# DLRM tower on one core: the first two hot tables as a pair, and another order of Gram gangs and layers

**Trace summary.** How to read it: one execution, slowest core, us unless ns; L and a number is a source line. 1 busy time by engine, 2 the same in 40 slices (tenths; PEclk the granted TensorE clock), 3 DMA queues, 4 the chain that set the end, 5 groups by cost and what they waited for, 6 DMA issues and landing times.

```text
span 107.4 us, 3591 instructions
## 1 busy us (share of the span) xinstructions
PE 100.9 (94%) x1568; PEld 88.5 (82%) x1568; DVE 65.6 (61%) x135; ACT 40.8 (38%) x69; POOL 59.4 (55%) x63
## 2 busy tenths in 40 slices
PE   4969997999999999999999999897999999999992
PEld 4956766888888889998998999796989979998890
DVE  1089999999999999995347211822155572132442
ACT  5059947958919909997112103010100001100000
POOL 3377787777777787787777777777760000000000
PEclk9999999999999999999999999999999999999999
DMA  2899999882854995111211643652142200052000
GB/s 29 251 369 382 388 398 383 260 299 76 276 212 89 430 391 174 34 47 49 55 55 49 218 117 76 206 130 56 50 153 91 67 0 6 6 171 67 0 0 1
DMA packets 8241, 16.41 MB, mean 153 GB/s; under 512 B 4257, under 2 KB 4513, under 8 KB 7970
## 3 DMA queue, kind: packets, MB, share of 16 engines
q1 hardware_dynamic: 5776, 11.48, 30.5%
q0 software_dynamic: 1792, 3.67, 11.9%
q10 hardware_dynamic: 658, 1.03, 2.9%
HBM read 14.41 MB, written 1.77 MB: 151 GB/s over the span
## 4 chain that ended last, share of the span: by engine, by line
PE 79%; DVE 11%; DMA 5%; issue 2%; ACT 1%; SPq 0%; ACTq 0%
PE gram L637 16%; PE acc L615 11%; PE acc L617 10%; PE acc L667 8%; PE turned L615 7%; PE acc L678 7%; PE turned L617 7%; DMA table<-in_hot 5%; DVE one_hot L359 4%; DVE table_lo L378 4%; PE acc L648 3%; PE gram L598 3%; PE turned L598 2%; PE acc L684 2%; PE turned L667 1%
## 5 line engine op out<-in xcount | busy, mean ns | idle before, releaser
L342 POOL DMA_INDIRECT rows<-in_tbl,ids_i x56 | 58.6, 1046 | 19.9 <-issue 16.4
L366 DVE TENSOR_SCALAR one_hot<-ids_bc,row_of 128x512 fp32r<-128x512 int16 (+1 forms) x49 | 28.4, 610 | 5.0 <-PE turned L617 3.6
L615 PE MATMUL turned<-one_hot,table_hi 128*128 128x512 f32 (+1 forms) x64 | 21.4, 352 | 0.9 <-ACT table_hi L514 0.8
L615 PE MATMUL acc<-one_hot,table_hi 128*128 128x512 f32 (+1 forms) x64 | 21.1, 348 | 0.0
L617 PE MATMUL acc<-one_hot,table_lo 128*128 128x512 f32 (+1 forms) x64 | 20.5, 339 | 0.5 <-DVE table_lo L378 0.5
L617 PE MATMUL turned<-one_hot,table_lo 128*128 128x512 f32 (+1 forms) x64 | 20.6, 339 | 0.0
L637 PE MATMUL gram<-vecs_t 128*27 128x27 f32 x1024 | 17.7, 228 | 0.9 <-issue 0.8
L637 PEld LDWEIGHTS gram<-vecs_t 128*27 128x27 f32 x1024 | 15.8, 150 | 3.0 <-issue 1.1
L568 ACT ACTIVATE gram_s<-gram 128x216 f32<-128x216 f32 x8 | 2.8, 352 | 37.6 <-PE gram L637 36.9
L378 DVE TENSOR_TENSOR table_lo<-table,table_hi 128x512 fp32r<-128x512 f32 (+1 forms) x26 | 16.4, 640 | 0.2 <-ACT table_hi L509 0.2
L426 DVE TENSOR_SCALAR h<-acc,vec 128x128 f32<-128x128 f32 x20 | 7.0, 352 | 12.7 <-PE acc L667 8.1
(11 more groups left out here) (41 smaller groups left out, 85.2 us busy)
## 6 DMA issues: line engine op xcount, KB each, us to landing
table<-in_hot SPq DMA_DIRECT2D x11, 512.0 KB, 5.2
w<-in_W_top SPq DMA_DIRECT2D x1, 1280.0 KB, 6.7
ids_bc<-in_hot_ids SPq DMA_DIRECT2D x1, 1024.0 KB, 7.8
rows<-in_tbl,ids_i POOLq DMA_INDIRECT x56, 4.0
scratch<-gram_s SPq DMA_DIRECT2D x8, 108.0 KB, 2.3
scratch<-gram_s ACTq DMA_DIRECT2D x8, 108.0 KB, 2.6
pairs<-scratch SPq DMA_DIRECT2D x4, 156.0 KB
table<-in_hot SPq DMA_DIRECT2D x2, 256.0 KB, 5.3
```

The source lines that it names most:

```text
L342: pool.indirect_dma_start(rows[:, t % RINGS, COLD.index(f), :], None, tables[f], bass.IndirectOffsetOnAxis(ap=ids_i[:, t, f:f + 1].bitcast ...
L366: nc.vector.tensor_scalar(two_of_hots(2 * p, c, h), ids_bc[:, 2 * p:2 * p + 2, hot_samples(h)], row_of[:, c:c + 1], None, ALU.is_equal).th ...
L615: nc.tensor.matmul(hot_bank(s, h), table_hi[:, s % SPLITS, c, :], picked, start=(c == 0), stop=False)
```

**Old kernel.**

| what | us |
|---|---|
| median of 3 runs (108.19 to 108.77) | 108.74 |
| the profiled execution's own time | 109.18 |
| its span in the profile | 107.4 |
| TensorE busy in the span | 100.9 (94%) |
| VectorE busy | 65.6 (61%) |
| ScalarE busy | 40.8 (38%) |
| GpSimd busy | 59.4 (55%) |

**Reference program.**

```python
e = jnp.stack([tbl_0[ids[:, 0]], ..., tbl_25[ids[:, 25]]], axis=1)
combined = jnp.concatenate([dense[:, None, :], e], axis=1)          # 512 x 27 x 128
interactions = jnp.einsum('bnd,bmd->bnm', combined, combined)
z = jnp.concatenate([dense, interactions[:, triu_i, triu_j]], axis=1)
h = jnp.concatenate([z, dense], axis=1)
h = jnp.maximum(h @ W_top1 + b_top1, 0.0)                          # 607 -> 512
h = jnp.maximum(h @ W_top2 + b_top2, 0.0)                          # 512 -> 256
y = h @ W_top3                                                     # 256 -> 1
```

**Change tried.** Tables 0 and 1 are loaded in halves by turns, rounded in halves by turns, and their one-hots are made for both at once, as those of all later pairs were. Of this first pair ScalarE makes two chunks' one-hots (6 and 7) instead of one, VectorE six; the low parts of both tables are made in four pieces each. In the list, four picks stand ahead of two gangs (two picks ahead of one gang before) for Gram 0 and 1. A first-layer piece of tile 0 moves in between the turns of tile 2, and the four gangs of Gram 2 have one layer piece between each two. At the end a first-layer piece of tile 3 moves ahead of the third layer of tile 2.

```diff
-    picks = [(s, c, None) for s in (0, 1) for c in range(C)]
-    picks += [(2 * p + i, c, None) for p in range(1, WHOLE) for c in range(C) for i in (0, 1)]
+    picks = [(2 * p + i, c, None) for p in range(WHOLE) for c in range(C) for i in (0, 1)]
...
-    PARTS = [4] + [2] * (S - 1)
-    lows = [(s, i) for s in (0, 1) for i in range(PARTS[s])]
+    PARTS = [4, 4] + [2] * (S - 2)
+    lows = [(s, i) for i in range(4) for s in (0, 1)]
...
-    LOW_BEHIND = {p: (0, 1, 3, 4) for p in range(1, WHOLE - 1)}
+    LOW_BEHIND = {0: (0, 0, 2, 2, 3, 4, 5, 5)}
+    LOW_BEHIND.update({p: (0, 1, 3, 4) for p in range(1, WHOLE - 1)})
...
-    IDS_FIRST = (1, 2, 4, S)
+    IDS_FIRST = (2, 4, S)
...
-        for k in range(2 * GANGS):
-            work += [("pick", k // GANGS, 2 * (k % GANGS)), ("pick", k // GANGS, 2 * (k % GANGS) + 1), ("gram", k // GANGS, k % GANGS)]
-        work += [("turn", 2, 0), ("turn", 2, 1), ("turn", 2, 2), ("one", 0, 0), ("turn", 2, 3), ("one", 0, 1)]
-        work += [("gram", 2, 0), ("gram", 2, 1), ("one", 0, 2), ("gram", 2, 2), ("one", 0, 3), ("gram", 2, 3)]
-        work += [("two", 0, 0), ("two", 0, 1), ("turn", 3, 0), ("three", 0, 0)] + one(1)
+        for k in range(0, 2 * GANGS, 2):
+            work += [("pick", k // GANGS, 2 * (k % GANGS) + n) for n in range(4)]
+            work += [("gram", k // GANGS, k % GANGS), ("gram", k // GANGS, k % GANGS + 1)]
+        work += [("turn", 2, 0), ("turn", 2, 1), ("one", 0, 0), ("turn", 2, 2), ("one", 0, 1), ("turn", 2, 3), ("one", 0, 2)]
+        work += [("gram", 2, 0), ("one", 0, 3), ("gram", 2, 1), ("two", 0, 0), ("gram", 2, 2), ("two", 0, 1), ("gram", 2, 3)]
+        work += [("turn", 3, 0), ("three", 0, 0)] + one(1)
...
-        work += [("dense", T - 1, o) for o in range(O1)] + rest(2) + one(3) + rest(3)
+        work += [("dense", T - 1, o) for o in range(O1)] + rest(2)[:2] + one(3)[:1] + rest(2)[2:] + one(3)[1:] + rest(3)
...
-            sp.dma_start(table[:, 0, 0:half, :], hot_tables[:, 0:half, :]).then_inc(half_landed, 16)
-            sp.dma_start(table[:, 0, half:C, :], hot_tables[:, half:C, :]).then_inc(table_landed[0], 16)
-            load_hot_ids(sp, 1)
-            for s in range(1, S):
+            for s in (0, 1):
+                sp.dma_start(table[:, s, 0:half, :], hot_tables[:, s * C:s * C + half, :]).then_inc(half_landed[s], 16)
+            for s in (0, 1):
+                sp.dma_start(table[:, s, half:C, :], hot_tables[:, s * C + half:s * C + C, :]).then_inc(table_landed[s], 16)
+            for s in range(2, S):
...
-            ids_there(0)
-            for c in range(3):
-                one_hot_made(0, c)
-            for i in range(PARTS[0]):
-                low_part(0, i)
-            for c in range(3, C - 1):
-                one_hot_made(0, c)
-            ids_there(1)
-            for c in range(C - 1):
-                one_hot_made(1, c)
-                if c in (1, 4):
-                    low_part(1, c // 4)
-            ahead = iter(lows[PARTS[0] + PARTS[1]:])
-            for p, h in [(p, None) for p in range(1, WHOLE)] + [(p, 0) for p in range(WHOLE, PAIRS)]:
+            ahead = iter(lows)
+            for p, h in [(p, None) for p in range(WHOLE)] + [(p, 0) for p in range(WHOLE, PAIRS)]:
                 ids_there(2 * p)
                 for c in range(C - 1):
-                    one_hots_made(p, c, h)
-                    if c in LOW_BEHIND[p]:
+                    if (2 * p, c, h) in made_at:
+                        one_hots_made(p, c, h)
+                    for _ in range(LOW_BEHIND[p].count(c)):
                         low_part(*next(ahead))
...
-            act.wait_ge(half_landed, 16)
-            nc.scalar.activation(table_hi[:, 0, 0:half, :], table[:, 0, 0:half, :], ACT.Copy).then_inc(hi_ready, 1)
-            act.wait_ge(table_landed[0], 16)
-            nc.scalar.activation(table_hi[:, 0, half:C, :], table[:, 0, half:C, :],
-                                 ACT.Copy).then_inc(hi_ready, 1)
+            for s in (0, 1):
+                act.wait_ge(half_landed[s], 16)
+                nc.scalar.activation(table_hi[:, s, 0:half, :], table[:, s, 0:half, :], ACT.Copy).then_inc(hi_ready, 1)
+            for s in (0, 1):
+                act.wait_ge(table_landed[s], 16)
+                nc.scalar.activation(table_hi[:, s, half:C, :], table[:, s, half:C, :], ACT.Copy).then_inc(hi_ready, 1)
+            squared(0, c=C - 2)
+            hot_last(0, c=C - 2)
+            high_part(2)
             squared(0)
             hot_last(0)
-            high_part(1)
-            squared(1)
-            hot_last(1)
-            high_part(2)
-            keep_hot(0)
             high_part(3)
             squared(2)
+            keep_hot(0)
+            keep_hot(1)
```

More of the change, by code:

```diff
@@ L69, in dlrm_tower @@
     halved = [(p, h) for h in (0, 1) for p in range(WHOLE, PAIRS)]
-    picks = [(s, c, None) for s in (0, 1) for c in range(C)]
-    picks += [(2 * p + i, c, None) for p in range(1, WHOLE) for c in range(C) for i in (0, 1)]
+    picks = [(2 * p + i, c, None) for p in range(WHOLE) for c in range(C) for i in (0, 1)]
     picks += [(2 * p + i, c, h) for p, h in halved for c in range(C) for i in (0, 1)]
     used_at = {u: n + 1 for n, u in enumerate(picks)}
-    made = [(s, c, None) for s in (0, 1) for c in range(C - 1)]
-    made += [(2 * p, c, None) for p in range(1, WHOLE) for c in range(C - 1)]
-    made += [(2 * p, c, h) for p, h in halved for c in range(C - 1)]
+    in_rounds = [(2 * p, None) for p in range(WHOLE)] + [(2 * p, h) for p, h in halved]
+    made = [(s, c, h) for s, h in in_rounds for c in range(C - (1 if s else 2))]
     made_at = {u: n + 1 for n, u in enumerate(made)}
-    rounds = [(0, None), (1, None)] + [(2 * p, None) for p in range(1, WHOLE)] + [(2 * p, h) for p, h in halved]
-    round_at = {u: n + 1 for n, u in enumerate(rounds)}
+    by_act = [(s, c, h) for s, h in in_rounds for c in range(C - (1 if s else 2), C)]
+    act_at = {u: n + 1 for n, u in enumerate(by_act)}
     kept = [(s, None) for s in range(2 * WHOLE)] + [(2 * p + i, h) for p, h in halved for i in (0, 1)]
@@ L146, in dlrm_tower @@
         table_landed = [sem(f"table_landed{s}") for s in range(S)]
-        half_landed = sem("half_landed")
+        half_landed = [sem(f"half_landed{s}") for s in range(2)]
         dense_landed = sem("dense_landed")
@@ L309, in _ @@
                 if s == 2:
+                    load_hot_ids(sp, 1)
+                if s == 3:
                     load_hot_ids(sp, 2)
-                if s == 3:
-                    load_hot_ids(sp, 3)
                 if s == 5:
@@ L356, in ids_there @@
                     dve.wait_ge(hot_ids_landed[(0, *IDS_FIRST).index(s)], 16)
-            def one_hot_made(s, c):
-                nc.vector.tensor_scalar(one_of_hots(s, c, None), ids_bc[:, s, :], row_of[:, c:c + 1], None,
-                                        ALU.is_equal).then_inc(hot_dve, 1)
             def one_hots_made(p, c, h):
-                s, was = place_before(2 * p, h)
-                dve.wait_ge(hot_used, max(used_at[s, c, was], used_at[s + 1, c, was]))
+                if p:
+                    s, was = place_before(2 * p, h)
+                    dve.wait_ge(hot_used, used_at[s + 1, c, was])
                 nc.vector.tensor_scalar(two_of_hots(2 * p, c, h), ids_bc[:, 2 * p:2 * p + 2, hot_samples(h)], row_of[:, c:c + 1],
@@ L369, in low_part @@
             def low_part(s, i):
-                if s == 0:
-                    dve.wait_ge(hi_ready, i * HALVES // PARTS[0] + 1)
+                if s < 2:
+                    dve.wait_ge(hi_ready, i * HALVES // PARTS[s] * 2 + s + 1)
                 elif i == 0:
-                    dve.wait_ge(hi_ready, s + HALVES)
+                    dve.wait_ge(hi_ready, s + 3)
                     if s >= SPLITS:
@@ L459, in _, with squared @@
             act.wait_ge(tried, 1)
-            def squared(s, h=None):
-                n = round_at[s, h]
-                count = 1 if s < 2 else 2
+            def squared(s, h=None, c=C - 1):
+                n = act_at[s, c, h]
                 if n == 1:
@@ L471, in squared, with hot_last @@
                     act.wait_ge(hot_act, n - 1)
[L472 to L485, removed]
+                nc.scalar.activation(square[:, :, hot_columns(s, h)], ids_bc[:, s:s + 2, hot_samples(h)],
+                                     ACT.Square, scale=-1.0, bias=row_of[:, c:c + 1]).then_inc(hot_square, 1)
+            def hot_last(s, h=None, c=C - 1):
+                act.wait_ge(hot_square, act_at[s, c, h])
+                if s:
+                    then, was = place_before(s, h)
+                    act.wait_ge(hot_used, used_at[then + 1, c, was])
+                nc.scalar.activation(two_of_hots(s, c, h), square[:, :, hot_columns(s, h)], ACT.Relu,
                                      scale=-1.0, bias=1.0).then_inc(hot_act, 1)
@@ L533, in _ @@
                     keep_hot(2 * p - 2)
-                keep_hot(2 * p - 1)
```

(9 more changed lines are left out.)

**Outcome.** The kernel now needs 1.6% less time.

The kernel after takes 107.14 us (median of four runs; 106.87 to 107.33) beside 108.75 for the kernel before: ratio 0.9844, 95% interval 0.9803 to 0.9885, or 1.6 us less. The span went from 107.4 to 105.5 us. The change lies in TensorE's order and gaps, so starts on TensorE are the measure. Each column is one execution; that of the last is the slowest of its four (112.05 us), and its stops are read for their places more than for their sizes.

What follows compares the result with a forecast made beforehand. TensorE, busy for 94% of the span, was taken to bound the kernel. Gains of 0.4, 0.8, 0.9 and 0.3 us made 2.4, of which about 1.9 was kept: 106.8 us predicted, from 105.9 to 108.2.

Steps and rivals of the forecast that it cites:

- four gains: TensorE's gaps removed: opening 0.4 us, gangs of Gram 0 and 1 0.8, Gram 2 0.9, end 0.3; 2.4 in all.
- some loss: Of 2.4 us about 1.9 kept: pairs may land late, one fetch wait may return in a Gram laid out two by two.
- Gangs of Gram 0 and 1: First table product after each gang takes 0.32 us, later ones 0.12; four of eight returns go away: 0.8 us.
- The feared stop of 0.8 us: Each of four doubled gangs of Gram 0 and 1 stops 0.8 us: about 109.5 us; chance of slower 0.11.
- Tile 2: Gram 2: covering the 0.3 us copy wait and removing a 0.8 us stop, less one 0.2 us return: 0.9 us.
- Opening: First tables' one-hots and low parts: VectorE saves about 1.3 us but waits longer for ids and rounding; 0.4 us on TensorE.
- End: Before tile 2's third layer, tile 3's first-layer piece fills VectorE's 0.36 us wait if its pairs have landed: 0.3 us.
- a guess in the forecast: Gram 2's 0.8 us stop at the end of two gangs in a row comes from the supply of instructions.

Runs made afterwards that it cites:

- that of the last: The kernel before in its own order, with 16 small products added behind TensorE's warm-up: 111.24 us, ratio 1.0186 (1.0097 to 1.0276).

**Why the prediction was right.**

The forecast was 106.8 us with a range of 105.9 to 108.2, by four gains and some loss; the kernel took 107.14, a ratio of 0.9844 (0.9803 to 0.9885). **The main cause is that TensorE, busy for 94% of the span, lost fewer gaps in two places of its order:** the work between Gram 1 and tile 3's transposes went from 13.26 to 11.76 us, since a layer piece covers a wait for VectorE's copy and the gangs of Gram 2 no longer use up TensorE's instructions two at a time; and the stretch of Gram 0 and 1 went from 17.68 to 16.69 us, since TensorE changes from table products to gangs four times and not eight. With the new order of tile 2 alone the kernel took 107.47 us (ratio 0.9864, 0.9796 to 0.9931); with the gangs two by two alone, 107.79 (0.9943, 0.9901 to 0.9984).

That the total came out so close is in part luck. Two gains were 0.8 us larger together than forecast, two others fell short by about as much, 0.8 us came back where 0.5 was allowed for, and 0.32 of the 1.9 us by which the span shrank is an earlier first table product, whose start varies that much by itself.

- **Gangs of Gram 0 and 1: right, 0.8 us forecast, 0.99 in the stretch.** The forecast took 0.20 us off for each of four returns from a gang to table products. One gang and the two picks behind it took 2.18 us from start to start (50.05 to 65.28, seven of them), two gangs and four picks 4.05 (50.54 to 54.59): 0.3 us for each return that went away, a little more than the 0.20 that the first slow product shows. Two of the four doubled gangs took 2.2 us instead of 2.0, which took a part of it back. The feared stop of 0.8 us in each of them did not come.
- **Tile 2: right in kind, 0.9 us forecast, 1.5 measured.** The waits view gave 0.3 us for the copy and 0.8 for the stop. Measured from start to start both cost more: the first two turns and the wait took 1.44 us where after they take 0.93, and the first two gangs of Gram 2 took 3.10 where the two alone, spaced out, take 1.06 + 1.03 (69.38 to 70.44, 71.53 to 72.56). A busy interval of TensorE in the profile reaches past the start of what comes next (table products that start every 0.23 us are shown 0.39 us long), so that the idle time behind it is counted too small. With the new order of tile 2 alone the layer piece between the turns also stood 0.37 us for its pairs; in the kernel after it stood for nothing.
- **Opening: wrong, 0.4 us forecast, none measured.** The step that failed is that saving 1.3 us of VectorE would reach TensorE. VectorE works in order, and its low parts of the two tables now wait for ScalarE's roundings ahead of the second chunk's one-hot (0.39 and 0.47 us, 0.9 in all), so that TensorE's second chunk starts at 9.06, 2.2 us behind the first, though its four products need 0.9 at 0.23 each. A wait of 0.55 us at 16.8 us went away in exchange. From the first table product to the first transposes it was 12.70 us and is 12.71; the first pair alone, with the old list of work, gave 108.67 us and a ratio of 1.0027 (0.9987 to 1.0067).
- **End: wrong, 0.3 us forecast, 0.14 lost.** The forecast moved a first-layer piece of tile 3 into a wait of 0.36 us for VectorE ahead of the third layer of tile 2. It made the landing of that piece's pairs a condition, and it is the condition that failed: they landed at 97.20, when the second layer's products were through, so that the moved piece waited for them, and the third layer, which had fitted into that time, now stands between the pieces. The kernel before showed it already: there the weight loads behind the third layer stood 0.25 us for the same pairs, so that the 0.36 us were no gap that this piece could fill. With the third layer alone put back the stretch from the second layer of tile 2 to that of tile 3 took 5.49 us instead of 5.65, and the kernel 106.79.
- **What came back: 0.79 us between Gram 3 and tile 2's second layer.** The forecast held that one stop like that of Gram 2, for nothing that the profile shows, might come back in a Gram laid out two by two. It did, though in Gram 3 and the layer piece behind it, which the change had not touched. Two stops that stood there before (0.17 and 0.15 us on the weight loads) became 0.59 and 0.55 us. They stand at the same products as before, to within one. Over the six kernels that run the same products there at those places the stretch took between 9.01 and 9.94 us in one execution each: 9.01 to 9.41 in the three with the gangs of Gram 0 and 1 one by one, 9.57 to 9.94 in the three with them two by two. Whether the change has a share in these 0.79 us is therefore not shown.

That these stops are waits for instructions was a guess in the forecast. Their place in TensorE's stream of instructions is shown now: 32 more products with their weight loads at the start of the old kernel, in time that TensorE had to wait anyway, moved each of its three stops by exactly 32 weight loads or products, and the kernel took 111.24 us (ratio 1.0186, 1.0097 to 1.0276). Two neighbouring stops are 256 instructions apart, and each ends 2.4 to 2.8 us after the start of a transfer of 0.02 MB on the queue for instructions. That TensorE waits for that transfer is concluded from these times; when a transfer begins, and so how long a stop gets, stays open. The Trainium skill, Advanced Engine Details and Errata, section ISA Cache, says that a line of an engine's instruction cache holds 256 instructions; the traces agree, with stops 256 apart.

**What to carry to other kernels.**

A stop of TensorE that "waits for nothing" in the middle of a run of tiny products is worth counting: if the stops lie 256 instructions apart, spread the tiny products between slower work, and expect that an edit ahead of them can move the stops elsewhere, so that its effect on the time is not all its own. Group products of one kind: each return from gangs to table products cost 0.3 us here. The two pull apart: grouping paid in Gram 0 and 1 (0.99 us), where table products stand ahead of each pair of gangs, and spreading paid in Gram 2 (1.0 us). And a busy-time saving on a feeding engine counts only up to the next wait in its order: follow the first consumer's starts before crediting it.

**What the runs showed that was not expected.**

64 instructions put into idle time at the start made the kernel slower by 1.9% (1.0186, 1.0097 to 1.0276), more than the whole change gained. Between Gram 3 and tile 2's second layer the one execution that was traced took 11.23 us instead of 9.15, with a stop of 1.55 us; what the others spent it on is not known. A stop in the same place also varies: the first two gangs of Gram 2, the same instructions, took 3.10, 2.44 and 2.72 us in the kernel before, with the gangs of Gram 0 and 1 two by two alone, and with the new opening alone. So a trace of one execution gives the place of such a stop, and its size only roughly.
